# A recommendation tower on one core: six steps of the first tile contracted whole in float32, and five small moves

## The chip, the core and the metric

One NeuronCore of a Trainium2 chip. Its engines run side by side, each through a queue of its own in strict order: PE (TensorE, matmuls), DVE (VectorE), ACT (ScalarE), POOL (GpSimd, here only as the issuer of gathers) and SP (SyncE, here only as the issuer of other DMAs). They meet through semaphores. The metric is device time in microseconds. The kernel before takes 260.95 us, the median of three runs (260.52 to 261.64).

## The reference

512 samples with 39 table lookups of 16 numbers each go through two layers of a compressed interaction network and a small dense tower:

```python
e = jnp.stack([tbl_0[ids[:, 0]], ..., tbl_38[ids[:, 38]]], axis=1)      # (512, 39, 16)
x = e
for W in (W0, W1):                                                       # (128, 39*39), (128, 128*39)
    inter = (x[:, :, None, :] * e[:, None, :, :]).reshape(B, last * F, D)
    x = jnp.einsum('bid,hi->bhd', inter, W)
    outs.append(x.sum(axis=-1))
h = concatenate([z, dense_ctx], axis=1)                                  # z = both outs
h = relu(h @ W_top1 + b_top1); h = relu(h @ W_top2 + b_top2); y = h @ W_top3
```

## The kernel before

The batch is cut in four tiles of 128 samples, a tile in four columns of 32 samples (times 16 embedding positions: 512 wide), a column in four steps. A tile so has 16 slots; slot n is step n mod 4 of column n div 4. Since e times e is symmetric, the first layer needs 780 pairs of fields, in six chunks of 128 and a remainder: steps 0 to 2 take two chunks each, step 3 the remainder.

**One step.** PE makes the partners of a step by a matmul with a 0/1 matrix (`partners`, into `sel_ps`), DVE multiplies them with the column's base rows (`multiply`, into `prod`), ACT rounds the product to PE's faster four-byte format (`products_hi`, `prod` to `prod_hi`), DVE subtracts to get the rest (`products_lo`, into `prod_lo`), and PE contracts: w0_hi and w0_lo times `prod_hi`, and in the next step w0_hi times `prod_lo` (`main`, into `x1_ps`). Both parts together stand for the float32 product. `prod` has four places, so the multiply of slot n waits until slot n - 4 is used up.

**Second layer.** ACT copies the finished column (`take_x1`), PE transposes it (`transpose_x1`), and forms a gram of it with the embeddings per sample (`gram`, with the diagonal matrices `e_diag`, three rounded matmuls a group, four groups a column). ACT copies the groups to `gram_sb` (`take_gram`). `layer2` contracts `gram_sb` with W1 in float32 over 39 fields, in five pieces at slots 4 to 8 of the next tile. `between` calls both.

**Embeddings.** POOL's only work is `look_up`: 114 indirect gathers into `emb`, tile by tile. 18 fields with small tables are found by matmuls with one-hot rows instead, in tile 0 all 18, in tiles 1 and 2 ten, in tile 3 four; so tile 0 has 21 gathers, tiles 1 and 2 have 29 each, tile 3 has 35. `split_emb` rounds the embeddings on ACT and subtracts on DVE, in three parts: part 0 the 18 small fields, part 1 the next 17, part 2 the last four. Each waits for its own gathers. When all parts are there, PE turns them (`transpose_emb`, slot -4 of the tile), ACT copies them to `embT`, and SP stores them to DRAM and loads them back as `e_diag`.

**Order.** It is written out by hand: on every engine `do_tile` runs one iteration per slot n, and the iterations of a tile go from -5 to 10, so that a tile's last five slots stand as n = -5 to -1 of the next. An iteration on PE issues the partners of n + 3 and the main matmuls of n, on ACT the rounding of n + 1, on DVE the multiply of n + 2 and the subtract of n + 1. Ahead of tile 0 stands the search in the small tables: `spread_batch` and `find_batch` on PE, `hot_batch` on ACT, `pick_batch` and `gather_batch` on DVE. `keep_busy` on PE multiplies rows that nobody reads.

## Time and profile before

| | |
|---|---|
| median of three runs | 260.95 us |
| the profiled execution | 261.07 us, its span 259.3 us |
| PE busy | 232.7 us, 90% of the span |
| DVE busy | 181.8 us, 70% |
| ACT busy | 163.7 us, 63% |
| POOL busy | 127.9 us, 49% |
| chain that ended last, by engine | PE 47%, POOL 21%, ACT 11%, issue 11%, DVE 7% |
| mean granted clock of PE | 0.961 of full |

A busy time says how long an engine had an instruction in work, not whether the end waited for it. The chain that ended last is followed back from the last instruction, at each step to what released it. Matmuls overlap, so their spacing, not their duration, is what one costs. Times within a profile count from the start of the span; the execution's own time has 1.8 us beyond it.

### The profile page before, as it was taken

The page shows a single profiled execution, that of the slowest core. Times are in us where ns is not written, and L with a number is a line of the kernel's source. Part 1 is how long each engine was busy: PE and PEld are TensorE (multiplying, and loading weights), DVE is VectorE, ACT ScalarE, POOL GpSimd, SP SyncE. Part 2 cuts the span into 40 slices and gives each one's busy share as a digit, 9 for nine tenths or more (in the row PEclk, how much of TensorE's full clock was granted, in tenths as well). Part 3 has the DMA queues.
Part 4 walks back from the last instruction along what each step waited for, and adds up shares of the span by engine and source line. Part 5 has one row for each costly group of instructions (what it writes and reads, how often), then busy time and mean ns, then how long its engine had stood idle before and what let it go on. Part 6 is the DMA issues. An engine that isn't in the chain of part 4 may idle for free.

```text
span 259.3 us, 3680 instructions
## 1 busy us (share of the span) xinstructions
PE 232.7 (90%) x1296; PEld 197.9 (76%) x1296; DVE 181.8 (70%) x210; ACT 163.7 (63%) x239; POOL 127.9 (49%) x118
## 2 busy tenths in 40 slices
PE   1897998987549997999999989999997999899996
PEld 1887856655428786898887779978786998699994
DVE  3486579999377998567989866697995768832200
ACT  5918525566148898326899852769987247889122
POOL 4777778788877878778788777400000000000000
PEclk9997599997967999999999999999999999999999
DMA  6996013211113311100242111003211100000000
GB/s 186 308 381 196 7 30 66 39 38 36 31 13 64 47 37 38 39 14 4 36 65 36 39 38 31 4 15 58 37 31 32 32 3 1 0 3 1 3 0 0
DMA packets 19559, 13.23 MB, mean 51 GB/s; under 512 B 13867, under 2 KB 18379, under 8 KB 19332
## 3 DMA queue, kind: packets, MB, share of 16 engines
q1 hardware_dynamic: 15892, 12.05, 18.2%
q0 software_dynamic: 3648, 0.94, 3.2%
q8 instruction: 10, 0.16, 0.2%
q14 instruction: 9, 0.07, 0.1%
HBM read 10.35 MB, written 2.62 MB: 50 GB/s over the span
## 4 chain that ended last, share of the span: by engine, by line
PE 47%; POOL 21%; ACT 11%; issue 11%; DVE 7%; DMA 2%; DVEq 0%; ACTq 0%
POOL emb L379 21%; PE gz_ps L496 14%; PE x_ps L460 5%; PE x_ps L461 5%; ACT gram_sb L708 5%; PE x_ps L465 4%; PE sel_ps L442 4%; ACT prod_hi L708 3%; DVE prod L914 3%; DVE prod_lo L890 3%; PE gz_ps L486 2%; ACT embT L708 2%; PE gz_ps L488 2%; PE gz_ps L487 2%; PE t_ps L425 2%
## 5 line engine op out<-in xcount | busy, mean ns | idle before, releaser
L379 POOL DMA_INDIRECT emb<-tbl_dram,ids_sb x114 | 127.7, 1120 | 37.1 <-issue 34.4
L708 ACT ACTIVATE prod_hi<-prod 128x1024 fp32r<-128x1024 f32 x64 | 60.8, 951 | 17.4 <-DVE prod L914 16.5
L890 DVE TENSOR_TENSOR prod_lo<-prod,prod_hi 128x1024 fp32r<-128x1024 f32 x48 | 58.5, 1220 | 13.8 <-ACT prod_hi L708 13.8
L914 DVE TENSOR_TENSOR prod<-sel_ps,base_sb 128x1024 f32<-128x1024 f32 x48 | 58.4, 1218 | 8.2 <-PE sel_ps L442 6.6
L708 ACT ACTIVATE gram_sb<-gz_ps 128x320 f32<-128x320 f32 x64 | 42.6, 768 | 4.8 <-PE gz_ps L488 4.7
L496 PEld LDWEIGHTS gz_ps<-gram_sb,w_sb 128*128 128x128 f32 x312 | 37.0, 192 | 6.8 <-ACT gram_sb L708 5.7
L496 PE MATMUL gz_ps<-gram_sb,w_sb 128*128 128x128 f32 x312 | 37.7, 276 | 4.4 <-ACT gram_sb L708 4.4
L460 PE MATMUL x_ps<-prod_hi,w_hi 128*128 128x512 f32 x96 | 39.6, 413 | 0.7 <-ACT prod_hi L708 0.7
L461 PE MATMUL x_ps<-prod_hi,w_lo 128*128 128x512 f32 x96 | 38.5, 401 | 0.0
L442 PE MATMUL sel_ps<-embT,sel_r 79*128 79x512 f32 x96 | 32.4, 420 | 6.3 <-DVE prod L914 6.2
L465 PE MATMUL x_ps<-prod_lo,w_hi 128*128 128x512 f32 x96 | 30.4, 398 | 0.0
L442 PEld LDWEIGHTS sel_ps<-embT,sel_r 79*128 79x128 f32 x96 | 15.9, 192 | 9.7 <-issue 5.1
L486 PE MATMUL gz_ps<-e_diag,x1T_hi 128*128 128x320 f32 x64 | 21.2, 331 | 1.6 <-ACT gram_sb L708 1.5
L460 PEld LDWEIGHTS x_ps<-prod_hi,w_hi 128*128 128x128 f32 x96 | 18.5, 193 | 4.6 <-ACT prod_hi L708 1.2
L461 PEld LDWEIGHTS x_ps<-prod_hi,w_lo 128*128 128x128 f32 x96 | 18.7, 195 | 3.8
L465 PEld LDWEIGHTS x_ps<-prod_lo,w_hi 128*128 128x128 f32 x96 | 18.1, 190 | 4.0
L708 ACT ACTIVATE x_sb<-x_ps 128x512 f32<-128x512 f32 x16 | 9.7, 606 | 17.3 <-PE x_ps L470 17.3
L488 PE MATMUL gz_ps<-e_diag,x1T_lo 128*128 128x320 f32 x64 | 20.2, 316 | 0.0
L487 PE MATMUL gz_ps<-e_diag,x1T_hi 128*128 128x320 f32 x64 | 20.1, 315 | 0.0
L890 DVE TENSOR_TENSOR x1T_lo<-t_ps,x1T_hi 128x512 fp32r<-128x512 f32 x16 | 11.0, 689 | 9.2 <-ACT x1T_hi L708 8.8
L486 PEld LDWEIGHTS gz_ps<-e_diag,x1T_hi 128*128 128x128 f32 x64 | 12.2, 191 | 5.2 <-ACT gram_sb L708 3.8
L708 ACT ACTIVATE x1T_hi<-t_ps 128x512 fp32r<-128x512 f32 x16 | 9.9, 620 | 9.4 <-PE t_ps L425 7.5
(125 smaller groups left out, 306.8 us busy)
## 6 DMA issues: line engine op xcount, KB each, us to landing
e_dram<-emb_split SPq DMA_DIRECT2D x64, 40.0 KB
e_diag<-e_dram SPq DMA_DIRECT2D x128, 20.0 KB
w_sb<-w_dram SPq DMA_DIRECT2D x1, 2496.0 KB
emb<-tbl_dram,ids_sb POOLq DMA_INDIRECT x114, 2.3
wt_sb<-wt_dram SPq DMA_DIRECT2D x2, 512.0 KB
gram_sb<-tables_a_dram SPq DMA_DIRECT2D x1, 640.0 KB, 4.2
gram_sb<-tables_b_dram SPq DMA_DIRECT2D x1, 640.0 KB, 6.4
prod<-w0a_dram SPq DMA_DIRECT2D x1, 448.0 KB, 6.9
```

The lines of the kernel that those rows point to most:

```text
L379: pool.indirect_dma_start(emb[:, tile, f * D:(f + 1) * D], None, tables[f], bass.IndirectOffsetOnAxis(ap=ids_sb[:, tile * F + f:tile * F + ...
L442: mm = nc.tensor.matmul(sel_ps[s % 2][:, a, :], selector(1 + 2 * s + a), column(c), start=True, stop=True)
L460: nc.tensor.matmul(x1_ps[:, :], w0_hi[:, k, :], prod_hi[:, s, a, :], start=(k == 0), stop=False)
L461: nc.tensor.matmul(x1_ps[:, :], w0_lo[:, k, :], prod_hi[:, s, a, :], start=False, stop=False)
L465: mm = nc.tensor.matmul(x1_ps[:, :], w0_hi[:, 2 * (s - 1) + a, :], prod_lo[:, s - 1, a, :], start=False, stop=False)
L486: nc.tensor.matmul(o, x1T_hi[:, c % COLS, g, :], e_hi, start=True, stop=False)
L487: nc.tensor.matmul(o, x1T_hi[:, c % COLS, g, :], e_lo, start=False, stop=False)
L488: nc.tensor.matmul(o, x1T_lo[:, c % COLS, g, :], e_hi, start=False, stop=True).then_inc(g_done, 1)
L496: mm = nc.tensor.matmul(z_ps[:, 0:P], w1_sb[:, j, :], gram_sb[:, j, :], start=(j == 0), stop=(j == F - 1))
L708: return nc.scalar.activation(o, i, ACT.Copy)
L890: return nc.vector.tensor_tensor(o, whole, hi, ALU.subtract)
L914: nc.vector.tensor_tensor(prod[:, s, :, :], sel_ps[s % 2][:, :, :], base, ALU.mult).then_inc(mult_done, 1)
```

## The change

**Whole steps.** In tile 0 the slots 0, 1, 4, 5, 8 and 9 (`WHOLE`) are not split: ACT's rounding and DVE's subtract are left out, and PE contracts the float32 product with the float32 weights, two matmuls a step in place of six. The weights must stay for that, so their sum is written to `w0_sb`, a part of `gram_sb` that is free until the first gram is copied. The waits count halves instead of slots, and the multiply of slot n + 4 behind a whole slot waits for PE's `main_done` in place of ACT's `hi_done`.

**Moves.** The three parts of `split_emb` for tiles 1, 2 and 3 stood at n = 8, 9 and 10 of the tile before. They now stand at 9, 11 and 11 for tile 1 and at 9, 10 and 11 for tiles 2 and 3, where 11 is n = -5 of the next tile. The dense input's rounding goes from tile 0 to tile 1 (ACT at n = 2, DVE at n = 5). The first piece of `layer2` goes behind the main matmuls of slot 4. The rounding of the tower's weights goes from n = -3 to -2 in the last round. A filler of 512 and 256 columns is added behind the first `spread_batch`.

```diff
-SPLIT_AT = [8, 9, 10]
+SPLIT_AT = {9: [(1, 0)], 11: [(1, 1), (1, 2)], 25: [(2, 0)], 26: [(2, 1)], 27: [(2, 2)],
+            41: [(3, 0)], 42: [(3, 1)], 43: [(3, 2)]}
+WHOLE = [0, 1, 4, 5, 8, 9]
...
+def whole(tile, n):
+
+    return tile * SLOTS + n in WHOLE
+
+
+def halves(steps_done):
+
+    return steps_done - len([n for n in WHOLE if n < steps_done])
...
-                if s < LAST:
-                    pe.wait_ge(hi_done, count(tile, SLOTS, n + 1))
+                done = count(tile, SLOTS, n + 1)
+                if whole(tile, n):
+                    pe.wait_ge(mult_done, done)
+                    for a in range(2):
+                        k = 2 * s + a
+                        mm = nc.tensor.matmul(x1_ps[:, :], w0_sb[:, k * H:(k + 1) * H], prod[:, s, a, :],
+                                              start=(k == 0), stop=False)
+                    mm.then_inc(main_done, 1)
+                elif s < LAST:
+                    pe.wait_ge(hi_done, halves(done))
...
-                if s > 0:
-                    pe.wait_ge(lo_done, count(tile, SLOTS, n))
+                if s > 0 and not whole(tile, n - 1):
+                    pe.wait_ge(lo_done, halves(done - 1))
...
                     if turn:
                         base_rows(tile, c + 1)
-                        between(tile, n)
+                        if c != 1:
+                            between(tile, n)
...
-                    if not turn:
+                    if not turn or c == 1:
                         between(tile, n)
...
             spread_batch(0)
+            keep_busy(1, 512, x1_ps)
+            keep_busy(1, 256, x1_ps)
             spread_batch(1)
...
             def products_hi(tile, n):
                 s = n % STEPS
+                if whole(tile, n):
+                    return
...
-                    if n in SPLIT_AT and tile + 1 < TILES:
-                        split_emb(tile + 1, [SPLIT_AT.index(n)])
-                    if first and n == 6:
+                    for t, p in SPLIT_AT.get(tile * SLOTS + n, []):
+                        split_emb(t, [p])
+                    if tile == 1 and n == 2:
                         dense_high()
...
-                    if last and n == -3:
+                    if last and n == -2:
                         weights_high(0)
...
                 if tile > 0 or n >= STEPS:
-                    dve.wait_ge(hi_done, count(tile, SLOTS, n - STEPS + 1))
+                    if whole(tile, n - STEPS):
+                        dve.wait_ge(main_done, count(tile, SLOTS, n - STEPS + 1))
+                    else:
+                        dve.wait_ge(hi_done, halves(count(tile, SLOTS, n - STEPS + 1)))
...
-                    if first and n == 10:
+                    if tile == 1 and n == 5:
                         dense_low()
...
-            nc.vector.tensor_tensor(w0a_sb, w0a_sb, w0b_sb, ALU.add).then_inc(w0_sum, 1)
+            nc.vector.tensor_tensor(w0_sb, w0a_sb, w0b_sb, ALU.add).then_inc(w0_sum, 1)
```

DVE around slots 8 to 12 of tile 0, before (L914 and L917 multiply, L890 is every subtract; `prod_hi` 32x512 is the last step's; `emb_split` 128x16x18, x17 and x4 are parts 0, 1 and 2 of tile 1):

```order
L890 TENSOR_TENSOR prod_lo<-prod,prod_hi 128x1024
L1024 TENSOR_REDUCE emb<-gram_sb 128x64 x2
L914 TENSOR_TENSOR prod<-sel_ps,base_sb 128x1024
L890 TENSOR_TENSOR prod_lo<-prod,prod_hi 128x1024
L890 TENSOR_TENSOR emb_split<-emb,emb_split 128x16x18
L917 TENSOR_TENSOR prod<-sel_ps,base_sb 96x512
L890 TENSOR_TENSOR prod_lo<-prod,prod_hi 128x1024
L890 TENSOR_TENSOR emb_split<-emb,emb_split 128x16x17
L890 TENSOR_TENSOR x1T_lo<-t_ps,x1T_hi 128x512
L914 TENSOR_TENSOR prod<-sel_ps,base_sb 128x1024
L890 TENSOR_TENSOR prod_hi<-prod,prod_hi 32x512
L890 TENSOR_TENSOR emb_split<-emb,emb_split 128x16x4
```

The same place after (L945 and L948 multiply, L918 subtracts):

```order
L945 TENSOR_TENSOR prod<-sel_ps,base_sb 128x1024
L948 TENSOR_TENSOR prod<-sel_ps,base_sb 96x512
L918 TENSOR_TENSOR prod_lo<-prod,prod_hi 128x1024
L918 TENSOR_TENSOR emb_split<-emb,emb_split 128x16x18
L918 TENSOR_TENSOR x1T_lo<-t_ps,x1T_hi 128x512
L945 TENSOR_TENSOR prod<-sel_ps,base_sb 128x1024
L918 TENSOR_TENSOR prod_hi<-prod,prod_hi 32x512
L945 TENSOR_TENSOR prod<-sel_ps,base_sb 128x1024
L918 TENSOR_TENSOR prod_lo<-prod,prod_hi 128x1024
L918 TENSOR_TENSOR emb_split<-emb,emb_split 128x16x17
L918 TENSOR_TENSOR emb_split<-emb,emb_split 128x16x4
```

The subtracts of slots 8 and 9 are gone, and parts 1 and 2 stand behind the subtract of slot 12.

PE in tile 1, slot 4, before (L445 and L419 partners and base row, L496 the second layer's first piece of seven fields, L460 and L461 the main matmuls of the slot, L425 the transposes of x1):

```order
L445 MATMUL sel_ps<-embT,sel_r 96x512
L419 MATMUL t_ps<-embT,sel_r 128x512
L496 MATMUL gz_ps<-gram_sb,w_sb 128x128 x7
L460 MATMUL x_ps<-prod_hi,w_hi 128x512
L461 MATMUL x_ps<-prod_hi,w_lo 128x512
L460 MATMUL x_ps<-prod_hi,w_hi 128x512
L461 MATMUL x_ps<-prod_hi,w_lo 128x512
L425 MATMUL t_ps<-ident_sb,x_sb 128x128 x4
```

And after (L458, L432, L483, L484, L519 and L438 in the same roles):

```order
L458 MATMUL sel_ps<-embT,sel_r 96x512
L432 MATMUL t_ps<-embT,sel_r 128x512
L483 MATMUL x_ps<-prod_hi,w_hi 128x512
L484 MATMUL x_ps<-prod_hi,w_lo 128x512
L483 MATMUL x_ps<-prod_hi,w_hi 128x512
L484 MATMUL x_ps<-prod_hi,w_lo 128x512
L519 MATMUL gz_ps<-gram_sb,w_sb 128x128 x7
L438 MATMUL t_ps<-ident_sb,x_sb 128x128 x4
```

The four main matmuls stand ahead of the piece, which before had to wait for the last gram copy with all behind it. It is so in tiles 1 to 3.

ACT at the boundary from tile 1 to tile 2, before (`prod_hi` 96x512 rounds slot 11, the next `prod_hi` slot 12, then slot 13; the first `emb_split` is part 1, the second part 2):

```order
L708 ACTIVATE emb_split<-emb 128x16x17
L708 ACTIVATE prod_hi<-prod 96x512
L708 ACTIVATE emb_split<-emb 128x16x4
L708 ACTIVATE prod_hi<-prod 128x1024
L708 ACTIVATE gram_sb<-gz_ps 128x8x40 x2
L708 ACTIVATE x_sb<-x_ps 128x512
L708 ACTIVATE gram_sb<-gz_ps 128x8x40 x2
L708 ACTIVATE prod_hi<-prod 128x1024
L708 ACTIVATE embT<-gz_ps 79x4x16x8 x2
L708 ACTIVATE embT<-t_ps 79x4x16x8
```

And after, with the same names:

```order
L734 ACTIVATE prod_hi<-prod 96x512
L734 ACTIVATE emb_split<-emb 128x16x17
L734 ACTIVATE prod_hi<-prod 128x1024
L734 ACTIVATE gram_sb<-gz_ps 128x8x40 x2
L734 ACTIVATE x_sb<-x_ps 128x512
L734 ACTIVATE gram_sb<-gz_ps 128x8x40 x2
L734 ACTIVATE emb_split<-emb 128x16x4
L734 ACTIVATE prod_hi<-prod 128x1024
L734 ACTIVATE embT<-gz_ps 79x4x16x8 x2
L734 ACTIVATE embT<-t_ps 79x4x16x8
```

Part 2 now stands between the last gram copies and the rounding of slot 13, in front of the copies of the transposed embeddings.

## Rows read from the trace of the kernel before

**Rows 1.** Chain of waits that ended last: start us, us, engine, what, line.

```profile
72.79 2.28 DMA emb<-tbl_dram,ids_sb
...
80.98 0.45 PE gz_ps L411 x4
...
81.45 1.37 ACT embT L708 x3
...
83.50 0.95 ACT prod_hi L708
...
130.61 0.95 ACT prod_hi L708
```

**Rows 2.** Timeline of ACT: start us, us, line, operation, tiles, form, count, [idle before].

```profile
31.54 0.31 ACT L708 ACTIVATE emb_split<-emb 128x64 fp32r<-128x64 f32 x1 [1.08 <-DMA emb<-tbl_dram,ids_sb]
...
75.09 0.31 ACT L708 ACTIVATE emb_split<-emb 128x64 fp32r<-128x64 f32 x1 [3.71 <-DMA emb<-tbl_dram,ids_sb]
...
84.89 0.60 ACT L708 ACTIVATE base_sb<-t_ps 128x512 f32<-128x512 f32 x1 [0.44 <-PE t_ps L419]
...
98.43 1.35 ACT L708 ACTIVATE gram_sb<-gz_ps 128x320 f32<-128x320 f32 x2 [0.56 <-PE gz_ps L488]
...
121.46 0.30 ACT L708 ACTIVATE emb_split<-emb 128x64 fp32r<-128x64 f32 x1
...
224.34 1.06 ACT L708 ACTIVATE prod_hi<-wt_sb 128x1024 fp32r<-128x1024 f32 x1 [0.86 <-PE x_ps L465]
```

**Rows 3.** Busy time by stretch, POOL's gathers alone: busy (count), clock, DMA, GB/s.

```profile
41.80:67.50 25.70, 21.36 (x15) 0.93 0.22 42
67.50:73.80 6.30, 4.73 (x5) 1.00 0.11 20
```

**Rows 4.** Timeline of POOL.

```profile
65.47 2.01 POOL L379 DMA_INDIRECT emb<-tbl_dram,ids_sb  x1 [0.30 <-issue]
...
84.24 0.94 POOL L379 DMA_INDIRECT emb<-tbl_dram,ids_sb  x1 [0.31 <-issue]
```

**Rows 5.** Timeline of DVE.

```profile
46.62 1.22 DVE L914 TENSOR_TENSOR prod<-sel_ps,base_sb 128x1024 f32<-128x1024 f32 x1
...
55.45 1.21 DVE L914 TENSOR_TENSOR prod<-sel_ps,base_sb 128x1024 f32<-128x1024 f32 x1
...
65.44 1.22 DVE L890 TENSOR_TENSOR prod_lo<-prod,prod_hi 128x1024 fp32r<-128x1024 f32 x1
...
84.48 1.22 DVE L890 TENSOR_TENSOR prod_lo<-prod,prod_hi 128x1024 fp32r<-128x1024 f32 x1 [2.02 <-ACT prod_hi L708]
```

**Rows 6.** Timeline of PE's matmuls.

```profile
26.92 3.78 PE L597 MATMUL sel_ps<-gram_sb,prod_lo 125*128 125x128 f32 x16
...
42.08 0.39 PE L460 MATMUL x_ps<-prod_hi,w_hi 128*128 128x512 f32 x1
42.31 0.40 PE L461 MATMUL x_ps<-prod_hi,w_lo 128*128 128x512 f32 x1
...
102.81 1.83 PE L496 MATMUL gz_ps<-gram_sb,w_sb 128*128 128x128 f32 x14 [1.47 <-ACT gram_sb L708]
```

**Rows 7.** Timeline of PE's weight loads, one ahead of each matmul pass.

```profile
33.42 0.19 PEld L653 LDWEIGHTS sel_ps<-gram_sb 125*128 125x128 f32 x1 [0.24 <-issue]
33.85 0.19 PEld L653 LDWEIGHTS sel_ps<-gram_sb 125*128 125x128 f32 x1 [0.24 <-issue]
```

**Rows 8.** Busy share by stretch: PE, weight loads, DVE, ACT, POOL (instructions), clock, DMA, GB/s.

```profile
20.00:21.00 1.00, 0.05 (x1) 0.05 (x1) 0.97 (x2) 0.97 (x2) 0.69 (x2) 1.00 1.04 292
23.00:32.00 9.00, 9.00 (x36) 7.83 (x36) 3.99 (x7) 5.88 (x8) 6.87 (x8) 0.50 0.11 15
...
69.00:73.00 4.00, 0.00 (x0) 0.00 (x0) 2.10 (x3) 1.18 (x2) 3.05 (x4) 1.00 0.10 16
74.00:80.00 6.00, 4.45 (x13) 3.40 (x12) 4.49 (x6) 4.57 (x8) 4.74 (x5) 0.50 0.23 33
81.00:100.00 19.00, 18.68 (x105) 16.12 (x104) 16.71 (x18) 16.66 (x26) 15.03 (x14) 1.00 0.26 45
```

More of the change, by code:

```diff
@@ L452, in main @@
                 if tile == 0 and n == 0:
+                    pe.wait_ge(w0_sum, 1)
+                if tile == 0 and n == 2:
                     pe.wait_ge(w0_ready, 1)
@@ L468, in main @@
                 if s == LAST:
-                    pe.wait_ge(lo_done, count(tile, SLOTS, n + 1))
+                    pe.wait_ge(lo_done, halves(done))
                     nc.tensor.matmul(x1_ps[:, :], w0_hi[0:LROWS, CHUNKS, :], prod_hi[0:LROWS, s, 0, :],
@@ L648, in find_batch, with keep_busy @@
                 mm.then_inc(found_done, 1)
-            def keep_busy(times, n):
+            def keep_busy(times, n, o=sel_ps[1][:, 0, :]):
                 for _ in range(times):
-                    nc.tensor.matmul(sel_ps[1][:, 0, 0:n], small_a[0:KEYS_A, 0:P], small_a[0:KEYS_A, 0:n],
+                    nc.tensor.matmul(o[:, 0:n], small_a[0:KEYS_A, 0:P], small_a[0:KEYS_A, 0:n],
                                      start=True, stop=True)
@@ L864, in _ @@
             act.wait_ge(w0_sum, 1)
-            copy(w0_hi[:, :, :].rearrange("p k h -> p (k h)"), w0a_sb).then_inc(w0_hi_done, 1)
+            copy(w0_hi[:, :, :].rearrange("p k h -> p (k h)"), w0_sb).then_inc(w0_hi_done, 1)
             hot_batch(2)
@@ L921, in products_lo @@
                 s = n % STEPS
-                dve.wait_ge(hi_done, count(tile, SLOTS, n + 1))
+                if whole(tile, n):
+                    return
+                dve.wait_ge(hi_done, halves(count(tile, SLOTS, n + 1)))
                 if tile > 0 or n >= STEPS:
@@ L980, in do_tile @@
                         products_lo(tile, n + 1)
-                    if n in SPLIT_AT and tile + 1 < TILES:
-                        split_emb(tile + 1, [SPLIT_AT.index(n)])
+                    for t, p in SPLIT_AT.get(tile * SLOTS + n, []):
+                        split_emb(t, [p])
                     if first and n == 6:
@@ L1102, in _ @@
             n = CHUNKS * H
[L1103 removed]
+            subtract(w0_lo[:, :, :].rearrange("p k h -> p (k h)"), w0_sb[:, 0:n],
                      w0_hi[:, 0:CHUNKS, :].rearrange("p k h -> p (k h)").bitcast(F32))
[L1106 removed]
+            subtract(w0_hi[64:96, CHUNKS, :], w0_sb[64:96, n:n + H],
                      w0_hi[64:96, CHUNKS, :].bitcast(F32)).then_inc(w0_ready, 1)
```

5 lines of the change are left out of this document (2 added, 3 removed).

## The prediction

> **What bounds the kernel now.** I read the busy shares first, then the chain that ended last, then the timelines of POOL, DVE, ACT and PE around the places where the chain changes engine. PE is the busiest engine, yet the chain does not stay on it: its first third is GpSimd's queue of indirect gathers (POOL), one after another. The chain leaves POOL with the gather issued at 72.79, which lands 2.28 us later, at 75.07 [rows 1]. That is the 50th of 114 gathers, the last one of tile 1 (21 belong to tile 0, 29 to tile 1). ACT has waited 3.71 us for it when it splits the last four fields [rows 2]. From there the chain goes over the transposes of tile 1's embeddings (80.98), the copies of them (81.45) and the split of products of slot 14, which starts at 83.50 [rows 1]; the same point of the next tile comes 47.11 later, at 130.61 [rows 1]. So what is worth something in tile 0 is only what makes gather 50 land earlier, or what lies between its landing and 83.50.
>
> **Why POOL took so long to gather 50.** Most issues take 0.95 us plus 0.30 between them. From 41.8 to 67.5 there are 15, busy 21.36 us: 7.1 us more than 15 x 0.95. In the next window 5 take 4.73 [rows 3]. The long ones all stand on one kind of DVE instruction: a subtract whose two inputs and output are in SBUF (products_lo above all). The issue at 65.47 took 2.01; the subtract of 65.44 ran until 66.66, 1.19 after that issue began, and 2.01 is 0.95 + 1.06. The issue at 84.24 began before the subtract of 84.48 and took 0.94 [rows 4, 5]. So an issue that begins while such a subtract runs waits for it, about 0.13 less than what is left of it; one that began before is not touched. Nine subtracts of products in this stretch hit nine issues.
>
> **Tile 0 after the change.** The six whole steps (0, 1, 4, 5, 8, 9) drop six ACT copies and six DVE subtracts of 1.22 us. PE pays: two float32 matmuls of 512 columns instead of six of the rounded type. The rounded one follows its neighbour by 0.23 (42.08 to 42.31) [rows 6], six are 1.40. The float32 one is two passes, each 0.43 after the other at full clock (33.42 to 33.85) [rows 7], so 0.86 a matmul and 1.72 a step: +0.32 x 6 = 1.9 us of PE. Per column PE then needs 3 x 0.46 for partners, 0.46 for the fourth partner and base, 3.44 for two whole steps, 1.39 + 0.23 for the rest, 0.45 for transposes: 7.4 us. DVE, which set the pace with 8.83 us from the multiply at 46.62 to that at 55.45 [rows 5], falls by 2 x 1.13 to 6.6. PE becomes tile 0's limit.
>
> Three columns from the first main matmul at 42.08 are 22.2, with 0.4 allowed each for taking x1, four gram groups (three matmuls of 320 columns each, by the 0.23 of 512 columns 1.8) and slot 12 (1.4): 68.7. The filler put into the hole in which PE stood idle (20 to 21, busy 0.05) may keep the clock of the following stretch, which ran at 0.50 with PE busy all 9 us from 23 to 32 [rows 8]: nothing to 4.5 us. But the last fields of tile 0 land at 31.54 whatever PE does [rows 2]; I reckon with 2.8, so PE stops at the transposes of tile 1 at 66, or at 69 without it. Both are before the gather, so neither the filler nor the 1.9 us is in the sum.
>
> **Term A, the gather.** Without any wait on a subtract gather 50 would issue at 72.79 - 7.1 = 65.7. Four full subtracts remain ahead of it (slots 2, 6, 10, 12). Each can cost 0 to 1.1; an issue finding a 1.22 us subtract at a random point of its 1.25 us beat waits 0.5 on average, so 2.0, and 0.8 for the short ones (last steps, weights, embedding splits), which cost almost nothing before but stand at other points now. Issue at 68.5 (bounds 65.7 and 71.3), landing at 70.8 instead of 75.07.
>
> Behind the landing the new places of the splits count. Before, both engines waited inside slots 9 and 10 with three slots still to do; now the last two splits stand in slot 11 behind the products of slot 12, all of which PE, ACT and DVE have done by then. After the landing come only ACT's copy (0.31 [rows 2]), DVE's subtract and 16 transposes: start at 71.35. PE will have been idle 2 to 5 us. After the idle 69 to 73 the clock was 0.50 from 74 to 80 [rows 8], so I take the transposes at half clock: 0.21 apart as the 128-column passes of 26.92 (16 in 3.78) [rows 6], 3.4 us. The last copy ends at 75.4, and slot 14 starts there, 8.1 before the 83.50 of the chain. The base row, which needs six matmuls of slot 13 and two partners first, is taken at about 77.1 instead of 84.89 [rows 2]: 7.8. I take **A = -7.8**. Full clock at once would give 1.5 more; another 3 us at half clock 1.2 less.
>
> The Trainium skill ("SBUF — State Buffer", on the engine side) calls the port pair of VectorE and GpSimd an exclusive lock that whoever starts first holds for its whole instruction. By this rule a subtract that starts under an issue waits too. The trace shows one half only: at 84.24/84.48 the subtract took its usual 1.22 [rows 4, 5]. By the rule four subtracts of tile 0 could start up to 0.95 late, 3.8 us in all, and the stop of PE would move from 66 to 70, still not past the landing.
>
> **Term B, the second layer's first piece.** In tiles 1 to 3 it stands before slot 4's main matmuls and waits for the last gram copy: PE idle 1.47 until 102.81 [rows 6]. The four matmuls of slot 4 (0.93) are ready by then and now go into this hole; all that follows on PE starts 0.93 earlier, and the engine has hardly a gap in a tile (18.68 busy of the 19 from 81 to 100) [rows 8]. **B = -2.8** (bounds 0 and 3 x 1.47). It lasts only as DVE and ACT follow; both wait for PE there.
>
> **Term C, the small moves.** In tiles 2 and 3 the last embedding split (ACT 0.30 at 121.46 [rows 2]) moves into the boundary where ACT is without a pause, and DVE's multiply of slot 14 stands behind it: +0.3 twice. Bounds 0 and 1.1 each, the latter if DVE's delay of its multiply is not made up. The two dense copies, of the size class of the 0.60 of 84.89, move from idle time to tile 1, slot 2; ACT waits for PE just behind them (0.56 at 98.43) [rows 2], so 0.1 stays of the 1.1 that is the upper bound. DVE's half moves to slot 5, in PE's stretch: 0. The weights' copy (1.06 at 224.34) made the last products and the gram copies wait [rows 2]; behind them it costs less: -0.2 (0 to -0.9). **C = +0.5**. SP's stores and loads of embeddings follow the split, some 4.5 us earlier with it, and are wanted only ten slots later: 0.
>
> **Sum.** The profiled execution took 261.07 us, 0.12 above the median 260.95: 261.07 - 7.8 - 2.8 + 0.5 = 251.0.
>
> **Rivals.**
> 1. The clock is full at the transposes, or few subtracts meet an issue. For it: the low stretches came and went in the trace after short pauses, not always alike. The Trainium skill ("TensorE: Matmul & The Clock Gate", what is actually happening) says the point of change differs from run to run; the rows show one run. Price -1.5: 249.5. Chance 0.13.
> 2. The lengthened issues are not DVE's doing, and POOL stays as it is. Against it: nine of nine, each with its remainder. Then the landing stays at 75.07 and A is 7.8 - 4.3 = 3.5: 255.3. Chance 0.08.
> 3. PE's tile 0 ends after the landing. For it: PE sets the pace there now, and at half clock a whole step costs 3.4 in place of 1.72. Against it: 2 to 5 us of cover. Every us past 70.8 costs one; some 3 of it: 254.0. Chance 0.12.
> 4. Slower: PE, idle for up to 5 us before tile 1, stays at half clock deep into it. In the 47 us of a tile PE is nearly always busy, so each us at half clock costs 0.5. From 20 us of it the gain of 10.1 is gone; a whole tile would be 261.07 - 10.1 + 23.5 = 274.5. Against it: the low stretch after the pause of 69 to 73 was over before 81, whose window to 100 is at 1.00 [rows 8]. Chance 0.03.
> 5. No change worth measuring, for a bound not seen here: 261. Chance 0.02.
>
> The forecast has 0.62. Its own range is 249 to 253. With half of rivals 1 to 3 the range is 248.3 to 254.8. A change of 0.5%, 1.3 us, is what a measurement can tell from none; by these cases faster has 0.95, within 0.02, slower 0.03.
>
> **What would show it.** Right: the 50th gather issues near 68.5 with at most four long issues between 40 and 68, ACT stands before the last split of tile 1 for some us with PE idle, transposes follow within 0.6 us of the landing, at half clock; the layer's first piece stands behind four main matmuls with 0.5 us of idle left. Wrong: issues still 2 us long with no subtract on them; PE busy up to the transposes with the fields long there; DVE waiting before slot 14's multiply in tiles 2 and 3 for over 1 us in the chain; a period between the starts of slot 14 that is not 47.11 - 0.93 + 0.3 = 46.5 us.

## The result, and the profile after

The kernel after takes 251.56 us, the median of four runs (251.20 to 252.25), beside 261.25 for the kernel before on the same chip. The ratio is 0.9635, with a 95% interval of 0.9603 to 0.9668: 3.7% faster. The forecast was 251.0. The profiled execution took 251.76 us, its span 249.9, the mean granted clock was 0.986 of full (before 0.961). 261.07 - 251.76 = 9.3 us were gained, where the sum had 10.1. One execution of a kernel further down, 258.13 us with six multiplies, fell in a slower state of the chip and is left out of that kernel's ratio.

The page of the kernel after, its busy times and first groups (line, engine, operation, tiles, count | busy us, mean ns | idle before, and what ended it):

```profile
PE 227.9 (91%) x1288; PEld 191.6 (77%) x1288; DVE 175.6 (70%) x204; ACT 157.2 (63%) x233; POOL 123.9 (50%) x118
...
PE 49%; POOL 20%; ACT 10%; issue 10%; DVE 8%; DMA 2%; DVEq 0%; ACTq 0%
...
L392 POOL DMA_INDIRECT emb<-tbl_dram,ids_sb x114 | 123.7, 1085 | 37.2 <-issue 34.4
...
L918 DVE TENSOR_TENSOR prod_lo<-prod,prod_hi 128x1024 fp32r<-128x1024 f32 x42 | 51.2, 1220 | 15.6 <-ACT prod_hi L734 15.6
```

There are 42 full subtracts left of 48 (a full one is 128x1024), and the busy time of POOL, whose work did not change, is 4.0 us less (123.9 for 127.9). Its share of the chain is still a fifth: gather 50 remains what tile 1 waits for.

Gather 50, three of the five gathers with a long issue (over 1.0 us) ahead of it, and the DVE instructions that stand at those times, from the timelines of POOL and of DVE after:

```profile
51.80 1.43 POOL L392 DMA_INDIRECT emb<-tbl_dram,ids_sb  x1 [0.30 <-issue]
...
58.55 1.74 POOL L392 DMA_INDIRECT emb<-tbl_dram,ids_sb  x1 [0.30 <-issue]
...
61.84 1.46 POOL L392 DMA_INDIRECT emb<-tbl_dram,ids_sb  x1 [0.30 <-issue]
...
68.60 0.94 POOL L392 DMA_INDIRECT emb<-tbl_dram,ids_sb  x1 [0.30 <-issue]
```

```profile
51.73 0.68 DVE L918 TENSOR_TENSOR prod_hi<-prod,prod_hi 32x512 fp32r<-32x512 f32 x1
...
58.24 1.23 DVE L918 TENSOR_TENSOR prod_lo<-prod,prod_hi 128x1024 fp32r<-128x1024 f32 x1 [0.53 <-ACT prod_hi L734]
...
61.79 0.68 DVE L918 TENSOR_TENSOR prod_hi<-prod,prod_hi 32x512 fp32r<-32x512 f32 x1
```

The issue of 58.55 finds a subtract that ends at 59.47, 0.92 later, and takes 0.79 more than 0.95. The one of 61.84 finds a short subtract of 0.68 that ends 0.63 later, and takes 0.51 more. Five issues are long from 41.90 on, not at most four: the short subtracts of the last steps count too. Gather 50 is issued at 68.60, where the sum had 68.5.

What follows the landing (70.78 by the chain of waits), from the timelines of ACT and of PE after:

```profile
70.80 0.31 ACT L734 ACTIVATE emb_split<-emb 128x64 fp32r<-128x64 f32 x1 [4.29 <-DMA emb<-tbl_dram,ids_sb]
...
75.69 1.05 ACT L734 ACTIVATE prod_hi<-prod 128x1024 fp32r<-128x1024 f32 x1
77.70 0.60 ACT L734 ACTIVATE base_sb<-t_ps 128x512 f32<-128x512 f32 x1 [0.96 <-PE t_ps L432]
...
119.47 0.28 ACT L734 ACTIVATE emb_split<-emb 128x64 fp32r<-128x64 f32 x1
...
122.73 1.07 ACT L734 ACTIVATE prod_hi<-prod 128x1024 fp32r<-128x1024 f32 x1
```

```profile
71.46 1.99 PE L424 MATMUL gz_ps<-ident_sb,emb_split 128*79 128x128 f32 x8 [5.49 <-DVE emb_split L918]
...
74.81 0.77 PE L483 MATMUL x_ps<-prod_hi,w_hi 128*128 128x512 f32 x1
75.38 0.63 PE L484 MATMUL x_ps<-prod_hi,w_lo 128*128 128x512 f32 x1
...
95.67 1.83 PE L519 MATMUL gz_ps<-gram_sb,w_sb 128*128 128x128 f32 x14 [0.51 <-ACT gram_sb L734]
```

PE has stood for 5.49 us, its transposes run at half clock, and so do the first main matmuls of slot 13 behind them: 74.81 to 75.38 is 0.57 and 75.38 to 75.81 is 0.43, where 0.23 is the spacing at full clock. The clock by stretch after (as [rows 8]):

```profile
66.00:70.00 4.00, 0.00 (x0) 0.00 (x0) 0.61 (x1) 0.51 (x1) 2.98 (x4) 0.89 0.13 22
71.00:73.00 2.00, 1.54 (x7) 1.54 (x8) 1.85 (x3) 1.43 (x3) 1.59 (x2) 0.50 0.08 13
73.00:75.00 2.00, 2.00 (x12) 2.00 (x11) 1.27 (x2) 1.42 (x3) 1.39 (x3) 0.50 0.38 59
75.00:76.00 1.00, 1.00 (x4) 0.80 (x4) 0.00 (x0) 0.81 (x2) 0.80 (x1) 0.53 0.43 70
76.00:100.00 24.00, 23.18 (x128) 19.74 (x127) 20.74 (x21) 20.44 (x32) 19.02 (x17) 1.00 0.25 44
```

### The profile page after: what moved, and what is told of

Its sections match the earlier page's. It is cut to its first block, busy times and chain, and to the rows that moved or that the text cites. A ratio compares the mean times of both kernels' runs of the same rounds, so it can differ in the third digit from the quotient of the medians.

```text
span 249.9 us, 3645 instructions
## 1 busy us (share of the span) xinstructions
PE 227.9 (91%) x1288; PEld 191.6 (77%) x1288; DVE 175.6 (70%) x204; ACT 157.2 (63%) x233; POOL 123.9 (50%) x118
## 4 chain that ended last, share of the span: by engine, by line
PE 49%; POOL 20%; ACT 10%; issue 10%; DVE 8%; DMA 2%; DVEq 0%; ACTq 0%
POOL emb L392 20%; PE gz_ps L519 14%; ACT gram_sb L734 5%; PE x_ps L483 5%; PE x_ps L488 5%; PE x_ps L484 5%; PE sel_ps L455 4%; DVE prod L945 3%; ACT prod_hi L734 2%; DVE prod_lo L918 2%; PE t_ps L438 2%; PE gz_ps L509 2%; PE gz_ps L511 2%; PE gz_ps L510 2%; PE gz_ps L424 2%
## 5 line engine op out<-in xcount | busy, mean ns | idle before, releaser
L392 POOL DMA_INDIRECT emb<-tbl_dram,ids_sb x114 | 123.7, 1085 | 37.2 <-issue 34.4
L945 DVE TENSOR_TENSOR prod<-sel_ps,base_sb 128x1024 f32<-128x1024 f32 x48 | 58.3, 1218 | 7.2 <-PE sel_ps L455 5.0
L734 ACT ACTIVATE prod_hi<-prod 128x1024 fp32r<-128x1024 f32 (+1 forms) x58 | 54.1, 937 | 13.2 <-DVE prod L945 12.3
L918 DVE TENSOR_TENSOR prod_lo<-prod,prod_hi 128x1024 fp32r<-128x1024 f32 x42 | 51.2, 1220 | 15.6 <-ACT prod_hi L734 15.6
L519 PEld LDWEIGHTS gz_ps<-gram_sb,w_sb 128*128 128x128 f32 x312 | 37.0, 192 | 4.0 <-ACT gram_sb L734 2.9
L519 PE MATMUL gz_ps<-gram_sb,w_sb 128*128 128x128 f32 x312 | 37.7, 276 | 1.6 <-ACT gram_sb L734 1.6
L483 PE MATMUL x_ps<-prod_hi,w_hi 128*128 128x512 f32 x84 | 34.1, 406 | 0.7 <-ACT prod_hi L734 0.7
L484 PE MATMUL x_ps<-prod_hi,w_lo 128*128 128x512 f32 x84 | 33.2, 395 | 0.0
L488 PE MATMUL x_ps<-prod_lo,w_hi 128*128 128x512 f32 x84 | 26.3, 394 | 0.0
L483 PEld LDWEIGHTS x_ps<-prod_hi,w_hi 128*128 128x128 f32 x84 | 16.1, 192 | 4.2 <-ACT prod_hi L734 1.2
L484 PEld LDWEIGHTS x_ps<-prod_hi,w_lo 128*128 128x128 f32 x84 | 16.1, 192 | 3.3
L488 PEld LDWEIGHTS x_ps<-prod_lo,w_hi 128*128 128x128 f32 x84 | 15.7, 188 | 3.5
L734 ACT ACTIVATE base_sb<-t_ps 128x512 f32<-128x512 f32 x16 | 9.6, 601 | 9.4 <-PE t_ps L432 8.4
L918 DVE TENSOR_TENSOR x1T_lo<-t_ps,x1T_hi 128x512 fp32r<-128x512 f32 x16 | 11.0, 688 | 6.2 <-ACT x1T_hi L734 5.9
```

The lines of the kernel that those rows point to most:

```text
L392: pool.indirect_dma_start(emb[:, tile, f * D:(f + 1) * D], None, tables[f], bass.IndirectOffsetOnAxis(ap=ids_sb[:, tile * F + f:tile * F + ...
L483: nc.tensor.matmul(x1_ps[:, :], w0_hi[:, k, :], prod_hi[:, s, a, :], start=(k == 0), stop=False)
L484: nc.tensor.matmul(x1_ps[:, :], w0_lo[:, k, :], prod_hi[:, s, a, :], start=False, stop=False)
L488: mm = nc.tensor.matmul(x1_ps[:, :], w0_hi[:, 2 * (s - 1) + a, :], prod_lo[:, s - 1, a, :], start=False, stop=False)
L519: mm = nc.tensor.matmul(z_ps[:, 0:P], w1_sb[:, j, :], gram_sb[:, j, :], start=(j == 0), stop=(j == F - 1))
L734: return nc.scalar.activation(o, i, ACT.Copy)
```

## The gain, place by place

The same instruction before and after, as start before minus start after:

| place | gained up to there | step |
|---|---|---|
| gather 50 landed, 75.07 to 70.78 | 4.29 | |
| tile 1's first base row, 84.89 to 77.70 [rows 2] | 7.19 | +2.90 |
| layer 2's first piece, tile 1, 102.81 to 95.67 [rows 6] | 7.14 | -0.05, dense copies |
| x1's transposes behind it, 105.41 to 97.33 | 8.08 | +0.94, piece behind the four matmuls |
| slot 14's rounding at the next boundary, 130.49 to 122.73 | 7.76 | -0.32, part 2 in the boundary |
| x1's transposes behind tile 2's piece, 152.54 to 143.84 | 8.70 | +0.94 |
| slot 14's rounding at tile 3's boundary, 177.60 to 169.27 | 8.33 | -0.37 |
| x1's transposes behind tile 3's piece, 199.64 to 190.41 | 9.23 | +0.90 |
| layer 2 in the last round, 238.13 to 228.81 | 9.32 | +0.09, weights' copy |
| end of the span, 259.3 to 249.9 | 9.4 | |

No run takes back the move of the dense copies or that of the weights' copy: their steps, 0.05 and 0.09, are named by what stands there.

## The experiments

The theory: DVE's subtracts on two SBUF inputs hold up POOL's issues, and gather 50's landing plus what follows it sets tile 1; the first piece's new place gives 0.93 a tile; the rest is small. The rivals: POOL is slowed by any DVE work, or by none; the moves alone bring the gain; the half clock is no cost of its own. Each ratio is against the kernel before on the same chip. "Expected" is the time that was forecast ahead of the run. "Against after" is the difference to 0.9635 of the changed kernel, times 261; the intervals, +-0.0018 to +-0.0062 in ratio, make it uncertain by 1 to 2 us, so the profiled executions carry the smaller differences.

| kernel | expected us | median us | ratio, 95% interval | against after |
|---|---|---|---|---|
| six subtracts back, result unread | 256.0 | 256.07 | 0.9807 (0.9752 to 0.9862) | +4.5 |
| six multiplies in their place | 251.6 to 252.6 | 253.60 | 0.9707 (0.9683 to 0.9730) | +1.9 |
| matmuls ahead of tile 1's transposes | 249.6 to 250.1 | 249.19 | 0.9542 (0.9525 to 0.9560) | -2.4 |
| without the new filler | 251.3 to 252.0 | 250.56 | 0.9595 (0.9576 to 0.9614) | -1.0 |
| nine whole steps | 249.7 | 248.73 | 0.9500 (0.9446 to 0.9554) | -3.5 |
| parts 1 and 2 together, tiles 2 and 3 | 250.9 | 252.94 | 0.9674 (0.9628 to 0.9721) | +1.0 |
| first piece ahead of the main matmuls | 254.4 | 253.61 | 0.9709 (0.9661 to 0.9756) | +1.9 |
| tile 1's splits where they were | 254.2 | 254.36 | 0.9734 (0.9687 to 0.9781) | +2.6 |
| no whole step | 256.1 | 255.50 | 0.9801 (0.9743 to 0.9859) | +4.3 |
| nine whole steps, three matmuls ahead | 247.0 | 247.61 | 0.9481 (0.9425 to 0.9537) | -4.0 |
| the same, tile 2's parts together | 246.7 | 247.61 | 0.9480 (0.9424 to 0.9536) | -4.0 |
| the same, without the new filler | 246.7 | 248.87 | 0.9520 (0.9458 to 0.9582) | -3.0 |

### Do the subtracts slow POOL, or DVE's work as such?

Two kernels put one DVE instruction of the old length back into each whole step. The first is a subtract with both inputs in SBUF, the second a multiply with one input in PSUM; both results are unread.

```diff
                 if whole(tile, n):
+                    dve.wait_ge(mult_done, count(tile, SLOTS, n + 1))
+                    subtract(prod_lo[:, s, :, :], prod[:, s, :, :], prod[:, s, :, :])
                     return
```

> The changed kernel, with DVE still doing a subtract of 128x1024 from SBUF to SBUF in each of the six whole steps; nobody reads what it writes. Theory (POOL's issues wait for such subtracts): the 50th gather issues 4 to 5 us later than in the changed kernel (near 73, not 68.6), its landing goes to about 75.2, and the time is 251.6 + 4.4 = 256.0. Rival (POOL is slowed by something else that the change removed, or the gain is the shorter work of tile 0): the 50th gather stays near 68.6 and the time within 1 us of 251.6.

```diff
+                    if whole(tile, n):
+                        nc.vector.tensor_tensor(prod_lo[:, s, :, :], sel_ps[s % 2][:, :, :], base, ALU.mult)
```

> The changed kernel, with six more multiplies of 128x1024 on DVE in the whole steps, each with one input in PSUM; nobody reads what they write. DVE has the same extra 7 us as with six subtracts. Theory (only an instruction with both inputs in SBUF holds POOL up): no issue is longer than 1.0 because of one of them, the 50th gather stays within 1 us of 68.6, and the time is 251.6 to 252.6, the upper end if DVE is not through slot 12 before the landing. Rival (any busy DVE holds POOL up, or DVE's load itself is what tile 0 costs): as with the subtracts, 255 to 256.

POOL with the subtracts back, one of the nine long issues and gather 50:

```profile
59.59 1.90 POOL L392 DMA_INDIRECT emb<-tbl_dram,ids_sb  x1 [0.30 <-issue]
...
71.54 0.94 POOL L392 DMA_INDIRECT emb<-tbl_dram,ids_sb  x1 [0.30 <-issue]
```

POOL with the multiplies, beside two DVE rows of that kernel:

```profile
47.29 0.94 POOL L392 DMA_INDIRECT emb<-tbl_dram,ids_sb  x1 [0.30 <-issue]
...
55.16 1.93 POOL L392 DMA_INDIRECT emb<-tbl_dram,ids_sb  x1 [0.30 <-issue]
...
67.38 1.54 POOL L392 DMA_INDIRECT emb<-tbl_dram,ids_sb  x1 [0.30 <-issue]
```

```profile
47.22 1.22 DVE L946 TENSOR_TENSOR prod_lo<-sel_ps,base_sb 128x1024 fp32r<-128x1024 f32 x1 [1.05 <-PE sel_ps L455]
...
55.05 1.22 DVE L918 TENSOR_TENSOR prod_lo<-prod,prod_hi 128x1024 fp32r<-128x1024 f32 x1 [0.65 <-ACT prod_hi L734]
```

The multiply of 47.22 stands on the issue of 47.29 for all of its length, and the issue takes 0.94; the subtract of 55.05 stands on the issue of 55.16 in the same way, and it takes 1.93. With the subtracts nine issues are long between 38 us and gather 50, which is issued at 71.54, 2.94 later than after; with the multiplies four are long, gather 50's own among them, and it is issued at 67.38, 1.2 earlier than after. So the kind of the instruction counts and not DVE's load, and the rival by which DVE does not slow POOL at all (rival 2) is ruled out. How many issues are long depends on where they fall, so the verdict rests on these pairs of rows more than on the totals.

A subtract and a multiply differ in their operation too. What decides between operation and inputs stands in the trace of the kernel before, where a subtract has one input in PSUM (`x1T_lo`, from `t_ps`) and an issue begins 0.11 us into it:

```profile
71.54 0.94 POOL L379 DMA_INDIRECT emb<-tbl_dram,ids_sb  x1 [0.30 <-issue]
```

```profile
71.43 0.68 DVE L890 TENSOR_TENSOR x1T_lo<-t_ps,x1T_hi 128x512 fp32r<-128x512 f32 x1
```

The issue takes 0.94. The fourteen traces agree: of the issues from 34 us on that begin at least 0.05 us into a DVE instruction with over 0.3 us of it left, all 306 under a full subtract with both inputs in SBUF took 1.11 or more; all 27 under the subtract from `t_ps` and all 264 under the full multiply took 0.94 to 0.96. The Trainium skill ("SBUF — State Buffer", who interferes with whom) says that a VectorE instruction with at most one SBUF input, outside its two-port modes, does not contend with GpSimd. By that rule the multiply of 47.22 costs POOL nothing, and the trace agrees (0.94).

With the subtracts the median came as expected (256.07), but not by the expected way alone: gather 50 was issued 2.94 later in place of 4 to 5, and PE stayed at half clock until near 80, so the base row came 3.65 later (81.35). That the median met the forecast so closely is luck in part; the profiled execution was 255.44.

The time of the second kernel missed its bound by 1 us, for another reason. In the profiled execution PE ended tile 0 at about 75.9, long behind gather 50: rival 3 of the prediction. The multiplies hold up DVE, and PE ran parts of tile 0 below full clock (0.83 from 40 to 50, 0.76 from 62 to 66, 0.82 from 66 to 70). A whole step of that kernel at full and one at mostly half clock:

```profile
47.02 1.88 PE L476 MATMUL x_ps<-prod,gram_sb 128*128 128x512 f32 x4
...
64.03 3.57 PE L476 MATMUL x_ps<-prod,gram_sb 128*128 128x512 f32 x4
```

Two of the six whole steps cost 3.0 us more that way (3.20 and 3.57 for 1.88). This execution took 254.99; three others, 253.22 to 253.60, have no profile. PE stood for only 1.00 us before the transposes at 76.91.

### What the wait costs on PE's clock

> The changed kernel, with six float32 filler matmuls of 512 columns on PE ahead of tile 1's transposes, in the 5.5 us in which PE waits for the last gather. Theory (those transposes and the next matmuls run at half clock because PE stood idle): the granted clock stays 1.00 from 71 to 77, the transposes take 1.9 instead of 3.5 us, the base row is copied 1.5 to 2.1 us earlier, time 249.6 to 250.1. Rival (ACT's copies of the transposes are the limit anyway): 251.2 to 251.6. If the filler runs past the landing, up to 0.5 us of that is given back.

```diff
+        w1_flat = w1_sb[:, :, :].rearrange("p f h -> p (f h)")
...
+                    if n == -4 and tile == 1:
+                        t_turn(tile, ("emb", 0))
+                        for _ in range(6):
+                            nc.tensor.matmul(t_ps[:, :], ident_sb[:, :], w1_flat[:, 0:512], start=True, stop=True)
                     if n == -4 and not last:
                         for q in range(4):
```

> The changed kernel without the new filler of 512 and 256 columns behind the first batch of the table search. Theory (tile 0's own work is not on the path): clock 0.50 from 23 to 32 as before, tile 0 starts 2.3 to 2.8 us later, PE's idle before tile 1's transposes shrinks from 5.5 to about 3, and the time stays 251.3 to 252.0. Rival (tile 0's end sets the time): 253.5 to 254.4.

```diff
             spread_batch(0)
-            keep_busy(1, 512, x1_ps)
-            keep_busy(1, 256, x1_ps)
```

PE with the matmuls in front:

```profile
65.90 5.31 PE L597 MATMUL t_ps<-w_sb,ident_sb 128*128 128x512 f32 x12
71.64 1.10 PE L425 MATMUL gz_ps<-ident_sb,emb_split 128*79 128x128 f32 x8 [0.43 <-DVE emb_split L923]
```

PE without the filler at the start:

```profile
71.20 2.00 PE L424 MATMUL gz_ps<-ident_sb,emb_split 128*79 128x128 f32 x8 [4.43 <-DVE emb_split L916]
...
74.31 0.47 PE L483 MATMUL x_ps<-prod_hi,w_hi 128*128 128x512 f32 x1
```

With PE busy through the wait the first eight transposes take 1.10 in place of 1.99, and the base row comes at 75.78, 1.92 before the 77.70 of after, although gather 50 was issued 0.09 later. That is the price of the half clock.

The kernel without the filler was expected to be the same and was 1.0 us faster (the two intervals overlap by 0.0011), by its profile too (span 248.9 for 249.9). Its clock was 0.86 from 24 to 32, where 0.50 had been expected. Tile 0's transposes start at 33.30 there for 32.51, gather 50 is issued 0.45 earlier, and the clock is back up at 74.3 rather than near 76: the 74.31 matmul is followed by its neighbour 0.32 later. PE had worked up to 66.8 and stood 4.43 us, not 5.49. Of the 1.02 by which its base row came earlier, 0.45 is the gather's issue, and the rest stands behind the landing, where the clock came back sooner. That the shorter pause brought it back sooner is not shown. The kernel with parts 1 and 2 together, treated below, stood longer than after and was back near 75.6:

```profile
71.69 2.00 PE L424 MATMUL gz_ps<-ident_sb,emb_split 128*79 128x128 f32 x8 [5.61 <-DVE emb_split L918]
```

What the rows do show is that nobody waits for tile 0's earlier end, so with six whole steps the new filler brought nothing that can be seen.

The Trainium skill ("TensorE: Matmul & The Clock Gate", HAM oscillation) tells of a kernel whose every wait for a DMA brings the clock to half, and whose remedy is to order the work so that TensorE stays warm. By that rule the matmuls in the wait help, and the trace agrees, with the base row 1.92 us earlier.

### The moves, one at a time

> The changed kernel with the second layer's first piece back ahead of slot 4's main matmuls. Theory: each of tiles 1 to 3 loses the 0.93 that the four matmuls now spend in the hole, 251.6 + 2.8 = 254.4, PE idle 1.5 before the piece instead of 0.5. Rival (what PE gains there it waits for later in the tile): 251.6 to 252.5.

```diff
-                        if c != 1:
-                            between(tile, n)
+                        between(tile, n)
...
-                    if not turn or c == 1:
+                    if not turn:
```

PE in tile 1 with the piece ahead of the main matmuls:

```profile
93.78 1.83 PE L519 MATMUL gz_ps<-gram_sb,w_sb 128*128 128x128 f32 x14 [1.42 <-ACT gram_sb L733]
95.36 0.48 PE L483 MATMUL x_ps<-prod_hi,w_hi 128*128 128x512 f32 x1
```

The idle time is back at 1.42 (0.51 after), the distance from one tile's piece to the next is 47.46 and 47.42 (after 46.51 and 46.57), so the piece gives 0.9 a tile, as the sum had. The whole came 0.8 under its expectation. In the profiled execution the clock had fallen near 20 with the filler in place, tile 0 started 4.7 us later, and PE stood for only 1.02 us before tile 1's transposes, which ran at full clock: the base row came 1.9 earlier than after. 2.8 lost and 1.9 gained are the 0.9 that the spans differ by (250.8 and 249.9). This was the fastest of the four executions (252.57); the one with the clock of after, 0.986, took 254.18, 2.6 above 251.56. The filler therefore does not keep the clock in every execution either:

```profile
19.48 2.63 PE L676 MATMUL x_ps<-gram_sb 125*128 125x512 f32 x4
22.04 1.93 PE L614 MATMUL sel_ps<-embT 40*125 40x128 f32 x8
```

Here its four passes take 2.63 us and the next eight matmuls 1.93; in the trace of after the four passes take 1.56.

> The changed kernel with tile 1's three splits back at slots 8, 9 and 10. Theory (ACT and DVE stand in slots 9 and 10 waiting for gathers 46 and 50, and slots 11 to 13 come only behind them): the 50th gather lands at 70.8 +- 1 as with the change, but the base row of tile 1 is copied some 9.5 us behind the landing instead of 6.9, so 251.6 + 2.6 = 254.2. Rival (only the landing counts): 251.3 to 252.2.

```diff
-SPLIT_AT = {9: [(1, 0)], 11: [(1, 1), (1, 2)], 25: [(2, 0)], ...
+SPLIT_AT = {8: [(1, 0)], 9: [(1, 1)], 10: [(1, 2)], 25: [(2, 0)], ...
```

ACT with tile 1's splits back:

```profile
69.44 0.31 ACT L734 ACTIVATE emb_split<-emb 128x64 fp32r<-128x64 f32 x1 [3.71 <-DMA emb<-tbl_dram,ids_sb]
...
73.88 1.06 ACT L734 ACTIVATE prod_hi<-prod 128x1024 fp32r<-128x1024 f32 x1
76.06 1.08 ACT L734 ACTIVATE embT<-gz_ps 79x512 fp32r<-79x512 f32 x2 [1.12 <-PE gz_ps L424]
...
79.50 0.60 ACT L734 ACTIVATE base_sb<-t_ps 128x512 f32<-128x512 f32 x1 [0.44 <-PE t_ps L432]
```

The base row comes 10.1 us behind the split that waits (after 6.9, before 9.8), since the products and gram copies of three slots stand between the split and the copies of the transposed embeddings. PE came to slot 12's matmuls at half clock here and was back up in the transposes. The split came 1.36 earlier than in after in this execution, so the base row lost 1.8 of the 3.2. By the ratio the kernel lost 2.6 as expected. The second step of the table of places, +2.90, is this move's.

> The changed kernel with no step contracted whole (every step of tile 0 split as before), all moves kept. Theory: the two subtracts a step that meet the gathers' issues are back, so gather 50 is issued near 72.8 and lands near 75.1 as in the kernel before; the base row follows the landing by the 6.9 us of the changed kernel, near 82.0 instead of 77.7, and everything behind it keeps its place: 4.3 us slower than the changed kernel, about 256.1 us. If TensorE comes to the transposes at the full clock it is 1.9 less, 254.2. Rival (the moves of the splits and the first piece are what bring the gain, the whole steps little): within 1 us of the changed kernel, about 252.5.

```diff
-WHOLE = [0, 1, 4, 5, 8, 9]
+WHOLE = []
...
-                    pe.wait_ge(w0_sum, 1)
-                if tile == 0 and n == 2:
                     pe.wait_ge(w0_ready, 1)
```

It came at 255.5 for 256.1 expected. Gather 50 was issued at 72.87 (before 72.79), eleven issues were long, and the base row came at 81.52, 3.8 later than after. PE's clock was back up 3.3 us after its transposes began (75.82, and 79.15 to 79.47 for the main matmuls), where after took 4.4; that fits the 0.5 by which it was faster than expected. By the ratios the whole steps bring 4.3 of the 9.3 us, by the profiled executions 3.7 (255.45 and 251.76), and the moves the rest. The kernel that keeps the whole steps on PE and ACT and gives DVE its six subtracts back lies at the same ratio (0.9807 beside 0.9801): what the whole steps bring comes from the subtracts that are gone.

> The changed kernel with the last embedding split of tiles 2 and 3 taken out of the boundary: parts 1 and 2 stand together in slot 10. Theory (the part in the boundary costs 0.32 and 0.41 there, read from how the two traces stand to each other before and behind it): 251.6 - 0.7 = 250.9, slot 14's rounding in tile 2 about 0.3 earlier. Rival (the cost is in DVE's queue and moves along with both parts): 251.3 to 251.7.

```diff
-... 26: [(2, 1)], 27: [(2, 2)], 41: [(3, 0)], 42: [(3, 1)], 43: [(3, 2)]}
+... 26: [(2, 1), (2, 2)], 41: [(3, 0)], 42: [(3, 1), (3, 2)]}
```

This one missed: 1.0 slower in place of 0.7 faster. Tile 2's boundary gave 0.3 as expected (slot 14's rounding at 122.40 for 122.73 in after), but in tile 3 ACT waited. Its timeline and POOL's:

```profile
163.60 0.31 ACT L734 ACTIVATE emb_split<-emb 128x64 fp32r<-128x64 f32 x1 [3.33 <-DMA emb<-tbl_dram,ids_sb]
```

```profile
160.00 0.95 POOL L392 DMA_INDIRECT emb<-tbl_dram,ids_sb  x1 [0.30 <-issue]
161.25 0.96 POOL L392 DMA_INDIRECT emb<-tbl_dram,ids_sb  x1 [0.30 <-issue]
```

The last gather of all is issued at 161.25, so its fields cannot be there at 160.3, where ACT stood for them. The late place of part 2 (166.01 in after, without a wait) looks like a loss of 0.4 when one counts the copy, and saves 1.5 in tile 3 (its piece came at 189.90 for 188.75, though it had been 0.3 ahead), since POOL's queue reaches its end only then.

### Further in the same direction

> The changed kernel with the third steps of columns 0 to 2 of tile 0 (slots 2, 6, 10) whole too. In the changed kernel's trace the subtracts of these three lengthen POOL's issues by 0.56, 0.58 and 0.79. Theory (the gather sets the time): the 50th gather issues about 1.9 earlier, near 66.7, and lands near 68.9; PE, with 1.0 us more of matmuls, is through slot 12 by 67; time 251.6 - 1.9 = 249.7, or up to 250.5 if short subtracts meet issues at their new places. Rival (PE's tile 0 is the limit by now): 251.6 to 252.6.

```diff
-WHOLE = [0, 1, 4, 5, 8, 9]
+WHOLE = [0, 1, 2, 4, 5, 6, 8, 9, 10]
```

One long issue is left ahead of gather 50, its issue is at 65.97, and the base row at 74.73, 2.97 earlier than after. The time came 1.0 under its expectation, in part because gather 50 was issued 0.7 earlier than expected. The issue bound of 65.7, which the prediction worked out for no wait at all, is reached to 0.3. PE stood for 2.90 us, and the transposes began at full clock and fell to half in mid-course:

```profile
69.02 1.15 PE L424 MATMUL gz_ps<-ident_sb,emb_split 128*79 128x128 f32 x8 [2.90 <-DVE emb_split L918]
69.97 1.06 PE L424 MATMUL t_ps<-ident_sb,emb_split 128*79 128x128 f32 x4
```

> Slots 2, 6 and 10 whole too, and three float32 matmuls of 512 columns on the identity just ahead of tile 1's transposes, whose product nothing reads. Theory: with nine whole steps TensorE waits 2.9 us for the landing and still falls to the half clock in the transposes; three matmuls of 0.86 us fill 2.6 us of that wait, the transposes run at the full clock, and the base row comes near 73.0 instead of 74.7: 1.7 below the kernel with nine whole steps alone, about 247.0 us. Rival (the half clock is not what the wait costs here, or the matmuls end behind the landing and delay the transposes by 0.5): 248.5 to 249.2.

> As the run before, and the second and third part of tile 2's embeddings split together in slot 26, tile 3's splits staying as the change has them. Theory: the one boundary gets its 0.3 us back, as tile 2's did when the parts stood together for both tiles, and tile 3's late gather is still met late: 0.3 less, about 246.7 us. Rival (tile 2's gather also isn't there in time now that all is 3 to 5 us earlier): ScalarE waits at the second part of tile 2, 0 to 1.5 us more than the run before, 247.0 to 248.5.

> As the run before, without the float32 filler that the change puts at the start of tile 0. Theory: tile 0 begins up to 0.8 us later and its end stays ahead of gather 50's landing or just behind it, the transposes run at the full clock with or without the filler: within 0.5 of the run before, about 246.7 us. Rival (with nine whole steps and the landing near 68.2, tile 0's own end is now last, so a later start costs its whole 0.8, or more if the clock is at half for longer): 247.5 to 248.5.

The three kernels stack the edits shown above, with three matmuls in place of six. With three matmuls ahead the clock is full throughout, and the base row follows the split that waits by 4.8 us, for 6.4 with nine whole steps alone (69.07 to 73.86, and 68.36 to 74.73). Of these 1.6 the base row shows only 0.9, because an issue of 1.72 us stood on a subtract at 63.56 and gather 50 came 0.86 later (66.83). By the medians it is 0.5 us (ratios 0.9500 and 0.9481), inside the intervals: the gain at the place is shown, that of the whole is not told from none.

Tile 2's parts together shorten the distance of the two pieces to 46.26 (138.00 - 91.74), for 46.57 without (138.41 - 91.84): 0.3 at its place, without a wait of ACT for the gather there. The median did not move (247.61 both).

Without the start filler the run expected to be equal was 1.3 slower by its median, though the intervals overlap. PE of that kernel:

```profile
35.77 1.07 PE L425 MATMUL gz_ps<-ident_sb,emb_split 128*79 128x128 f32 x8 [0.53 <-DVE emb_split L921]
...
69.27 2.74 PE L597 MATMUL t_ps<-w_sb,ident_sb 128*128 128x512 f32 x6
71.84 1.04 PE L425 MATMUL gz_ps<-ident_sb,emb_split 128*79 128x128 f32 x8
```

The clock was at 0.50 from 22 to 28, tile 0's transposes started at 35.77 for 32.39 with it, and tile 0's work on PE ended at 69.3, behind the landing (gather 50 issued at 65.86, near 68.0). DVE's last split ended at 70.4, and the three matmuls, which stand there whether they are needed or not, held the transposes up to 71.84, 1.4 longer. So in this execution tile 0's own end is last, and the start counts again; with six whole steps it did not. Its four runs lay at 247.75, 248.13, 249.60 and 249.63; that the start goes both ways without the filler would explain the two groups, but only one execution has a profile, so this stays open.

The best kernels are nine whole steps with three matmuls ahead, with or without tile 2's parts together: 247.61 us, ratio 0.948, about 4 us below the changed kernel.

## Why the prediction was right, and where not

**What bounds.** Right. The chain still leaves POOL at gather 50 (68.60), and tile 1 hangs on it.

**The price of a subtract.** Right in mechanism, by the two kernels that differ in the kind of one instruction. The issue of 68.5 came at 68.60. The count was low by one: five long issues in place of at most four, because two short subtracts of last steps, 0.68 us, cost 0.48 and 0.51. They were in the sum, as 0.8 for all short ones. That it came so close is luck in part: in the other executions with six whole steps and no added DVE work gather 50 was issued between 67.11 and 68.72. The upper bound of 71.3 does not follow from its own terms (65.7 + 4.4 + 0.8 = 70.9); nothing hung on it.

**Term A, -7.8 for a measured -7.19.** Its first half came out (landing 70.8, measured 70.78). The second half, what lies behind the landing, was mis-sized: 6.3 us to the base row, measured 6.92. The transposes began 0.68 behind the landing, just over the 0.6 that the prediction allowed, and took 3.35 of the 3.4 said. The step that failed stands behind them: slot 13's matmuls were priced at full clock. The clock stayed at half up to 75.8, a microsecond into them, so the base row waited 0.96 for PE. The kernel with matmuls in the wait shows that the half clock costs 1.92 in all; "full clock at once would give 1.5 more" was 0.4 short of it.

**Term B, -2.8.** Measured 0.94, 0.94 and 0.90, with 0.51 of idle time left where 0.5 was said; and 0.9 a tile when undone.

**Term C, +0.5.** 0.32 and 0.37 for the boundaries (0.3 each), 0.05 for dense (0.1), 0.09 back for the weights (0.2): +0.65. So of the 0.8 by which the gain fell short of the sum, 0.6 is term A's and some 0.15 term C's. The price of the late place was near and its use was not seen: it spares ACT in tile 3 a wait of 3.33 us, worth 1.5 to the kernel, now that all is 9 us earlier and POOL's last issue only 2.9 (163.23 and 160.36).

**The filler.** "Nothing" in the sum was near, its reason only half right. The cover held: PE ended tile 0 at 66.0, the 66 of the prediction. Leaving the filler out was 1.0 us faster, of which 0.45 is gather 50's issue; why the clock came back sooner there stays open. The reckoned 2.8 earlier start was 2.6 in the trace (35.14 to 32.51), yet without the filler only 0.8 of it was lost and PE ended at 66.8, not 69, and other executions started at 35.77 without and 37.22 with it: the start differs more by the execution than by the filler.

**The rivals.** The full clock (1) did not come, in the profiled execution. POOL untouched (2) is refuted. PE last (3) did not come, by 5 us of cover, but did in the kernel with multiplies. No whole tile at half clock (4): from 76 to 100 it is 1.00. The period of 46.5 between the starts of slot 14 is 46.54 from tile 2 to tile 3 (122.73 and 169.27). From tile 1 to tile 2 it is 47.04 (75.69 and 122.73), as the matmuls at half clock stand behind tile 1's slot 14: by its letter that sign failed once.

## What to carry to other kernels

When a queue of indirect gathers sets the pace, count the vector instructions with two SBUF inputs that meet its issues; removing them pays although neither engine is full. By the rows, an input in PSUM would spare the queue too; no kernel here was made faster that way. Place the instruction that waits for the last gather behind all work that does not need it, tile by tile, by when the gather lands and not by a uniform rule. Where the matrix engine must wait, look at what the clock does behind the wait: matmuls nobody reads, placed in it, gained 1.9 us at the base row here, and they are worth having only as long as they end before the data comes. Shortening the work ahead of such a wait brought nothing.
